# Cross-attention on one core: a new order of every engine's steps, with places of their own for the row sums' reciprocal, turn, store and load

## What was changed

All places are new, for every engine and every stage. Until now the reciprocal and the turn of a group's sums had no places of their own: they stood right behind the group's last turn of probabilities. Now `recip` and `sums_turn` have their own entries, as the sums' store and load already had. Work, tiles, semaphores and waits are the same. Of the tables, which are long, the diff shows the entries for the row sums and some beside them in the prologue (`pro`), the first batch and the last; `w_hi kv` and `w_lo kv` are shown by their first tile. The numbers of one stage count from that stage's start.

```diff
--- before.py
+++ after.py
...
     "pro": {
-        "x_lo C": (13.190, 13.627, 15.646, 18.300, 19.947, 21.525, 22.520, 22.612),
+        "x_lo C": (14.7558849, 17.6654059, 20.5735169, 26.3855307, 32.186396, 35.078578, 37.9653642, 40.8461651),
...
         "w_hi kv": (
-            (0.254, 9.476),
...
+            (15.5358626, 19.2731348),
...
         "w_lo kv": (
-            (-0.011, 13.186),
...
+            (23.4795238, 29.2859634),
...
     "first": {
-        "stack": (52.701, 77.364, 82.777, 111.918, 118.414, 153.577, 168.308, 197.908),
+        "stack": (54.5150407, 73.6708242, 87.1847657, 109.0389026, 119.2461472, 148.5753079, 169.0445682, 194.3863693),
...
+        "recip": (81.3960209, 108.9842953, 128.9219635, 153.0997313, 177.255953, 200.154589, 219.3957843, 241.2761491),
...
+        "sums_turn": (83.6671024, 109.7999261, 132.4545373, 157.4976114, 179.7523912, 201.8257905, 220.3129993, 244.2202125),
...
-        "sums_store": (80.5220, 102.3625, 127.6700, 146.7260, 172.2245, 198.4480, 214.5985, 239.4240),
+        "sums_store": (83.823229, 107.348923, 127.8289963, 157.1841415, 180.5021096, 200.20711, 220.6024075, 240.670254),
...
-        "sums_load": (82.7825, 105.3675, 134.3865, 160.1420, 191.6730, 203.6545, 224.3275, 240.6580),
+        "sums_load": (93.8941505, 112.4297927, 138.1919713, 165.687194, 188.3510055, 205.8408085, 227.1897842, 244.8699865),
...
-        "mask": (24.296, 24.711, 21.366, 23.287),
+        "mask": (36.2841748, 58.0654775, 15.5602893, 28.8099334),
...
     "last": {
+        "recip": (32.3881247, 51.6997789, 76.7428817, 101.121369, 132.8856749, 160.3794087, 183.3717146, 219.6738029),
...
+        "sums_turn": (35.2741284, 56.7392274, 77.8017888, 104.4686643, 136.4746725, 163.0385514, 188.4437674, 222.2459102),
...
-        "sums_store": (26.9840, 51.1965, 70.2605, 94.3720, 120.4400, 171.3695, 187.9545, 202.0840),
+        "sums_store": (24.7427135, 76.3205166, 96.130287, 132.8448319, 164.5922638, 204.030723, 257.7653396, 298.2608443),
...
-        "sums_load": (37.7795, 55.8090, 80.4040, 102.8245, 139.9075, 173.0025, 187.9546, 202.0841),
+        "sums_load": (36.6989048, 83.4628934, 107.1785486, 143.9921293, 169.1325647, 215.1176884, 270.9124186, 305.3094907),
...
-        "x_lo E": (61.290, 68.848, 98.394, 126.516, 148.242, 178.547, 194.028, 209.595),
+        "x_lo E": (84.747708, 98.6798559, 157.9539661, 213.9891144, 336.7783536, 632.0401974, 1039.7146022, 233.4646209),
...
         "w_load o": (
-            (38.060, 42.183),
-            (42.172, 49.481),
-            (59.947, 64.036),
-            (66.313, 66.804),
...
+            (38.8468694, 49.6174906),
+            (43.1463909, 62.7291691),
+            (64.9573034, 71.7097418),
+            (78.6795695, 81.0712315),
...
 
@@ -987,9 +995,7 @@
                 for n in range(PV_PARTS - 1):
                     put(at["pvp"][g][n], "pv", g, n)
                 put(at["pv"][g], "pv", g, PV_PARTS - 1)
-                put(at["turn"][g][3] + 0.001, "recip", g)
-                put(at["turn"][g][3] + 0.5, "sums_turn", g)
-                for what in ("sums_store", "sums_load", "v_load", "sel", "norm"):
+                for what in ("recip", "sums_turn", "sums_store", "sums_load", "v_load", "sel", "norm"):
                     put(at[what][g], what, g)
                 if kind != "last":
                     put(at["o_store"][g], "o_store", g)

```

More of the change, by code:

```diff
@@ L23 @@
     "pro": {
[8 rows of a table removed]
[8 rows of a table added]
         "mm kv": (
[4 rows of a table removed]
[4 rows of a table added]
         ),
         "w_load kv": (
[L39 to L42, removed]
+            (8., 13.8),
+            (19.3621102, 17.4617459),
+            (38.1425036, 43.6708293),
+            (30.6906807, 32.5612277),
         ),
         "w_hi kv": (
-            (0.254, 9.476),
-            (26.820, 27.674),
-            (46.657, 48.048),
-            (38.949, 39.940),
+            (15.5358626, 19.2731348),
+            (21.772019, 25.5333769),
+            (48.2457202, 50.7231343),
+            (39.4443239, 45.7476631),
@@ L49 @@
         ),
         "w_lo kv": (
-            (-0.011, 13.186),
-            (24.405, 25.436),
-            (47.052, 48.130),
-            (40.073, 41.150),
-        ),
[L56 to L59, removed]
+            (23.4795238, 29.2859634),
+            (43.7204203, 46.5876015),
+            (69.2494659, 72.0362709),
+            (57.9851196, 63.6362046),
+        ),
@@ L60 @@
+        "keep kv": (24.2782985, 38.1774126, 53.1750137, 49.4844273),
+        "hi kv": (30.5780889, 43.233839),
+        "lo kv": (49.4472156, 60.8106621),
+        "store kv": (34.425846, 41.8326861),
         "mm Q": (
-            (30.820, 32.580, 33.042, 33.504, 33.648, 34.428, 37.386, 38.682, 40.965, 41.309, 41.586, 41.629),
+            (32.902311, 33.7169334, 34.5192291, 35.3093686, 36.0875507, 36.8539996, 37.6089605, 38.3526964, 39.0854846, 39.8076135, 40.5193796, 41.2210846),
         ),
@@ L63 @@
         "w_load Q": (
-            (23.287, 24.722),
+            (21.2581391, 26.9291861),
         ),
         "w_hi Q": (
-            (32.104, 35.773),
+            (26.7923775, 34.3758245),
         ),
         "w_lo Q": (
-            (34.630, 38.930),
+            (52.2988077, 55.1419636),
         ),
[L72 to L77, removed]
+        "keep Q": (44.4907511,),
@@ L78 @@
+        "hi Q": (46.9966917,),
+        "lo Q": (66.4428352,),
+        "store Q": (49.132728,),
+        "v_turn": (None, None, 57.9552054, 52.0122806),
+        "v_store": (None, None, 68.5318506, 56.2983225),
     },
@@ L119 @@
+            (89.0542136, 97.8070147, 101.3927857, 104.8312464),
+            (113.0452047, 116.2880146, 122.0647121, 125.4530474),
+            (133.3450793, 138.7462753, 146.8633569, 148.6540442),
+            (159.2470762, 165.3279279, 169.6320718, 173.8892134),
+            (182.2254532, 185.4907038, 192.776562, 196.8490946),
+            (203.5117931, 207.8013813, 213.0781053, 216.6678939),
+            (224.0088059, 230.6139848, 233.4913068, 238.3411757),
         ),
         "pv_out": (
-            (88.499, 88.976, 92.985, 94.480),
@@ L138 @@
-        "mask": (24.296, 24.711, 21.366, 23.287),
[8 rows of a table removed]
+            (86.5010096, 87.3622148, 89.0690072, 93.2046221),
+            (111.1160563, 111.8790249, 114.1648395, 119.4653785),
+            (132.6793542, 133.3936823, 137.6600197, 139.7857764),
+            (154.8594454, 155.5883442, 160.7039908, 168.7767936),
+            (178.4168396, 179.1683048, 179.9217013, 187.5697344),
+            (204.3384999, 205.1459543, 212.340761, 217.7840728),
+            (227.4121298, 229.5556518, 230.9737657, 235.8855033),
@@ L175 @@
+            (154.7361697, 157.3531793),
+            (165.2064123, 173.0620017),
+            (178.2983941, 186.1470643),
+        ),
[4 rows of a table added]
         "mm q": (
             None,
[7 rows of a table removed]
[7 rows of a table added]
         ),
@@ L186 @@
             None,
-            (42.845, 46.949),
-            (52.434, 52.712),
-            (58.529, 60.846),
-            (68.136, 70.358),
-            (91.222, 92.261),
-            (102.368, 105.421),
-            (115.089, 122.108),
+            (47.3172274, 50.9322434),
+            (52.723642, 59.8248015),
+            (63.328195, 66.8020576),
+            (70.248654, 71.9597391),
+            (90.5406335, 95.5714318),
+            (102.2908278, 105.6613962),
+            (114.13099, 117.5391672),
         ),
@@ L196 @@
             None,
-            (49.173, 53.107),
-            (57.894, 64.469),
-            (70.346, 72.139),
-            (79.020, 86.938),
-            (106.881, 109.065),
-            (115.595, 117.656),
-            (125.756, 132.246),
+            (51.949074, 54.3858071),
+            (55.5879074, 60.3207818),
+            (69.223083, 74.3938073),
+            (85.6226733, 97.2081036),
+            (103.4488555, 105.7582065),
+            (115.6852846, 120.9678731),
+            (126.1607258, 128.3550575),
         ),
@@ L206 @@
             None,
-            (50.099, 56.183),
-            (57.313, 68.834),
-            (71.861, 72.646),
-            (74.217, 78.560),
-            (98.755, 103.586),
-            (107.060, 122.012),
-            (122.638, 133.081),
-        ),
[4 rows of a table removed]
+            (74.8129134, 77.5793766),
+            (80.3356985, 85.8282439),
+            (88.5547082, 91.2716609),
+            (96.687132, 102.0670871),
+            (107.4145521, 115.3799882),
+            (120.6634298, 123.295968),
+            (128.5540271, 131.1770726),
+        ),
[4 rows of a table added]
@@ L236 @@
+            (193.0731294, 201.1035398),
+            (209.9614451, 214.6933338),
+            (221.5606708, 225.9683631),
         ),
         "w_lo Q": (
-            (179.350, 184.439),
-            (193.032, 195.551),
-            (210.521, 211.432),
-            (224.028, 227.497),
-        ),
```

(332 more changed lines are left out.)

316 lines of the change are left out of this document (103 added, 213 removed), and 552 rows, old and new, of the table PLACES.

## What the kernel has to compute

```python
# 8 batches, 512 queries, 512 context rows, H = 1024, 32 query heads of 32, 8 key/value heads (4 queries' heads each)
q = hidden @ Wq + bq;  k = context @ Wk + bk;  v = context @ Wv + bv
scores = einsum('bkgld,bksd->bkgls', q, k) / sqrt(32) + mask
attn = softmax(scores, axis=-1)
out = einsum('bkgls,bksd->bkgld', attn, v) -> (b, l, H)
x = out @ Wo + bo + hidden
result = (x - mean(x)) * rsqrt(var(x) + 1e-6) * gamma + beta        # float32 throughout
```

## The kernel as it stood

| | before |
|---|---|
| time, median of 3 runs | 1725.74 us (1722.06 to 1733.64) |
| profiled execution: time, span | 1720.14 us, 1718.3 us |
| TensorE (PE) busy | 1578.8 us, 92% |
| VectorE (DVE) busy | 1457.2 us, 85% |
| ScalarE (ACT) busy | 1343.5 us, 78% |
| GpSimd (POOL) busy | 900.6 us, 52% |
| mean granted TensorE clock | 0.977 |
| DMA moved | 342.87 MB, mean 200 GB/s |

### Its profile

The page is one execution under the profiler, slowest core; times in us unless marked ns, Lnnn a source line. Parts: engine busy times, 40 slices in busy tenths (PEclk is TensorE's granted clock), DMA queues, the critical chain, the costliest instruction groups (busy, mean ns, idle before and its releaser), DMA issues. The chain is left out here.

```text
span 1718.3 us, 38272 instructions
## 1 busy us (share of the span) xinstructions
PE 1578.8 (92%) x13792; PEld 1083.3 (63%) x13792; DVE 1457.2 (85%) x2837; ACT 1343.5 (78%) x3122; POOL 900.6 (52%) x668
## 2 busy tenths in 40 slices
PE   5888778999899999999999999999999999998986
PEld 3555445666567666676666676676666766666654
DVE  4588779888878998899988899799988999786986
ACT  4577667877888698887988789786998879785794
POOL 6325323445755268444775358453684447655373
PEclk9899989999999999999999999999999999999998
DMA  9886777667785778947787488857788486875532
GB/s 223 221 220 181 204 191 190 176 181 182 216 245 172 173 206 258 274 132 194 211 288 207 135 206 229 269 171 174 208 253 271 139 196 201 276 212 163 129 101 105
DMA packets 377917, 342.87 MB, mean 200 GB/s; under 512 B 158080, under 2 KB 260480, under 8 KB 377728
## 3 DMA queue, kind: packets, MB, share of 16 engines
q1 hardware_dynamic: 373952, 339.88, 71.1%
q10 hardware_dynamic: 3776, 0.54, 0.3%
HBM read 262.15 MB, written 84.41 MB: 202 GB/s over the span
## 5 line engine op out<-in xcount | busy, mean ns | idle before, releaser
L1889 PE MATMUL bank<-ring_hi,w_sb 128*128 128x512 f32 x2368 | 790.4, 400 | 36.4 <-issue 14.9
L1670 ACT ACTIVATE probs<-probs,shift 128x512 f32<-128x512 f32 x1024 | 731.3, 720 | 50.2 <-DVE shift L1768 49.4
L1768 DVE CUSTOM_DVE_ANT_0 probs<-bank,mask_l 128x512 f32<-128x512 f32 x1024 | 653.4, 679 | 108.5 <-PE bank L1948 88.5
L1566 POOL TENSOR_TENSOR w_sb<-w_raw,w_sb 128x512 fp32r<-128x512 f32 x320 | 413.0, 1297 | 585.1 <-ACT w_sb L1627 584.7
L1784 DVE STREAM_TRANSPOSE turned_p<-probs 128x2048 f32<-128x2048 f32 x256 | 588.5, 2303 | 75.4 <-ACT probs L1670 65.1
L1889 PEld LDWEIGHTS bank<-ring_hi,w_sb 128*128 128x128 f32 x2368 | 446.6, 190 | 176.9 <-issue 58.5
L1889 PE MATMUL bank<-ring_lo,w_sb 128*128 128x512 f32 x1184 | 469.5, 397 | 0.0
L1948 PE MATMUL bank<-k_stack,q_stack 96*128 96x512 f32 x1024 | 354.7, 416 | 43.6 <-DMA q_stack<-q_hi_d 28.9
L1968 PE MATMUL bank<-turned_p,v_all 32*32 32x512 f32 x8192 | 295.8, 612 | 22.6 <-issue 13.8
L1948 PEld LDWEIGHTS bank<-k_stack,q_stack 96*128 96x128 f32 x1024 | 190.1, 191 | 176.0 <-issue 55.9
L1627 ACT ACTIVATE w_sb<-w_raw 128x512 fp32r<-128x512 f32 x320 | 198.2, 627 | 84.9 <-DMA w_raw<-in_L_xattn_Wq_dram 26.1
(11 more groups left out here) (73 smaller groups left out, 826.4 us busy)
## 6 DMA issues: line engine op xcount, KB each, us to landing
w_raw<-w_d SPq DMA_DIRECT2D x144, 256.0 KB, 4.0
q_stack<-q_hi_d SPq DMA_DIRECT2D x128, 256.0 KB, 4.3
w_raw<-in_L_xattn_Wo_dram SPq DMA_DIRECT2D x128, 256.0 KB, 3.2
q_hi_d<-part_hi SPq DMA_DIRECT2D x64, 256.0 KB, 3.2
q_lo_d<-part SPq DMA_DIRECT2D x64, 256.0 KB, 3.6
q_stack<-q_lo_d SPq DMA_DIRECT2D x64, 256.0 KB, 4.0
v_all<-v_d SPq DMA_DIRECT2D x256, 64.0 KB, 2.5
o_sb<-r_d SPq DMA_DIRECT2D x256, 64.0 KB, 2.5
```

The source lines that it names most:

```text
L1566: nc.gpsimd.tensor_tensor(w_sb[:, n % NW, 1, :, :], w_raw[:, n % NW, 1, :, :], w_sb[:, n % NW, 0, :, :].bitcast(F32), ALU.subtract).then_i ...
L1670: nc.scalar.activation(probs[:, st % 2, h, :], probs[:, st % 2, h, :], ACT.Exp, scale=-1.0, bias=shift[:, g % 2, i:i + 1], accum_out=sums[ ...
L1768: nc.vector.tensor_tensor_reduce(out=probs[:, st % 2, h, :], in0=S_ps[h][:, :], in1=mask_l[:, lb, :], scale=-1.0, scalar=HIGHEST, op0=ALU. ...
L1889: mm = nc.tensor.matmul(C[c][:, :], w_sb[:, n_w, (1, 0, 0)[third], d % 4, :], (hi, lo, hi)[third], start=(n == 0), stop=(n == 23))
```

## Timing with the edit

Faster: a run takes 3.4% less time than it did.

| | before | after |
|---|---|---|
| time, median of 4 runs each | 1727.49 us | 1668.33 us (1665.42 to 1670.44) |
| ratio of times | | 0.9655, 95% interval 0.9618 to 0.9693 |
| span of the profiled execution | 1718.3 us | 1663.1 us |
| TensorE busy, idle in the span | 1578.8, 139.5 us | 1560.9, 102.2 us |
| mean granted TensorE clock | 0.977 | 0.982 |

A forecast was written before the change was run, and what follows sets the result against it. The prediction took TensorE to bound the kernel, busy in 92% of the span. Its sum was 1725.7 - 7.5 - 10 - 5 + 3 = 1706 us, range 1680 to 1738.

The forecast's parts named there:

- The row sums' own steps: Reciprocal and turn of each group's sums on VectorE: their new places move 27 us in all and remove none.
- The blocked queue in the last batch: Last batch, DMA queue: third Wo tile's weight load put ahead of group 1's sums load, about -7.5 us.
- The middle batches: Middle batches, DMA queue: another -5 us from short queue waits, an estimate.
- only TensorE's gaps can be won: Whole kernel: TensorE is busy in 92% of the span, so only its gaps can be won.
- Prologue and first batch: Prologue: TensorE's first wait longer, +3 us; first batch: queue unblocked, half of the query-stack waits won, -10 us.
- The way to the other side: Late sums block VectorE's maxima; 4 us landings in 8 groups, about 1745 us; slower by over 1%: 0.22.

## Review

### Why the prediction was right in its direction and wrong in its size

**Main cause.** The gain of 59 us comes from orders of all engines and of the DMA queue that were changed together. Marked by the start of the turn of each batch's last sums on VectorE, 7.3 us of the 55.2 us between the two traces lie in the prologue and the first batch, 27.4 us in the next six batches and 20.0 us in the last. With the new order of every engine in the third to the last batch alone, and the old one ahead of it, the kernel took 1690.75 us against 1721.14 us (ratio 0.9797, 0.9746 to 0.9848), and four batches inside took 782.15 us, where the old order took 801.40 us. With TensorE's new order in these middle batches and all else old it took 1835.46 us, and with TensorE's old order in the new kernel 1823.4 us: each is over 100 us slower than the kernel before, 1721.11 us beside them. So TensorE's list does not hold the gain, nor do all the other lists together without it; an engine's order is worth what the others deliver at that moment. The new order of the queue alone, or of VectorE, ScalarE or GpSimd alone, was not run, so how the gain divides among these lists stays open.

**The row sums' own steps.** The prediction held that new places for reciprocal and turn move 27 us of VectorE's work and gain nothing. That was right as far as can be told: with the two put back behind the last turn of probabilities, and all else new, the ratio to the kernel before was 0.9652 (0.9631 to 0.9673), with the whole change 0.9655 (0.9618 to 0.9693).

**The blocked queue in the last batch, forecast -7.5 us.** Here the mechanism held. In the trace before, the queue stood 9.7 us ahead of a load of sums until GpSimd had made a low part, and the weights behind it were late. With this one load moved behind those weights, and nothing else, the ratio was 0.9947 (0.9915 to 0.9979), some 9 us (4 to 15); in the new kernel the queue's wait is 1.3 us. The wait also cost clock, by the windows view of the kernel before:

```profile
1550.00:1555.00 5.00, 0.00 (x0) 0.00 (x0) 1.23 (x5) 0.82 (x2) 0.11 (x1) 0.82 0.93 261
1555.00:1560.00 5.00, 3.70 (x11) 3.05 (x12) 1.12 (x2) 4.37 (x11) 2.51 (x3) 0.50 0.96 318
1560.00:1565.00 5.00, 5.00 (x26) 4.10 (x25) 3.58 (x6) 1.84 (x6) 4.85 (x3) 1.00 0.36 106
```

TensorE ran no matmul in the first window, so that the lower clock lengthened none there, and had a granted clock of 0.50, that is 1.2 of 2.4 GHz, in the next; of the 3.70 us for which it was busy there the clock took half, an estimated 1.9 us. The Trainium skill, page "TensorE: Matmul & The Clock Gate", Part 1, says that the throttled clock is the default and that activity releases it; these rows agree, with 0.50 behind the window without a matmul and 1.00 in the window after that. On the queue, the page "DMA: Bandwidth & Descriptors" of the Trainium skill, section "Anatomy of one DMA — SWDGE (gpsimd) path", says that DMA engines do not wait on semaphores and that a wait happens on the issuing sequencer ahead of dispatch; the trace agrees, with 9.7 us in which that queue issued nothing.

The term was too small for the batch, though: between the turn of the seventh batch's last sums and that of the eighth's it fell from 205.4 to 185.4 us, 20.0 us. With the whole new order in the last batch alone the kernel gained 15 us (ratio 0.9913, 0.9882 to 0.9944), some 6 us more than with the one load moved, though the two intervals overlap; in the traces the rest of the 20 us came only with new batches ahead of it.

**The middle batches, forecast -5 us in all.** This is the step that failed: the prediction held that only TensorE's gaps can be won, and put the middle batches at 5 us of short queue waits. From the last group of the first batch to that of the seventh the new kernel's lead grew from 7.3 to 34.7 us, 27.4 us. Over four of these batches TensorE's idle time fell from 25.3 to 14.8 us, by twice the whole term. Busy time, which the prediction took as fixed, fell as much, from 776.11 to 765.92 us. Counted in the two traces from each matmul's start to the next one's, or to its own end, the projections' matmuls took 454.6 us before and 446.1 us after, the scores' 137.7 and 134.6 us, those with V 140.3 and 142.0 us.

Two single steps were tried as the cause, and both fell. Drawing lone projection steps together left the busy time at 775.54 us and the ratio at 0.9987 (0.9962 to 1.0011). Moving two stack loads ahead in the queue took the wait for them from 12.7 to 0.8 us and left the ratio at 0.9991 (0.9961 to 1.0022), as 5.4 us of waiting for weights came up in their place. Which steps of the new order free the busy time is open. An estimated 3 us of it are the clock, which in the kernel before fell to 0.53 and 0.78 in the two 5 us windows from 1075 us, with TensorE busy for 4.16 and 5.00 us of them; no 5 us window of the new kernel's four batches is below 0.99.

**Prologue and first batch, forecast +3 and -10 us.** The sum came out at -7.3 us, near the forecast -7, but by luck, as both parts were larger. At the turn of the first group's sums the new kernel was 8.0 us behind. TensorE's first wait was 1.2 us longer (17.5 instead of 16.3 us) where 3 us were forecast; in all it waited 30.2 us for weights in the first 236 us, where the kernel before has 17.0 us for the context's low part and 2.5 us for weights. In the rest of the batch, up to the turn of the last group's sums, the new kernel made up 15.3 us. The windows view of this stretch, and two of TensorE's waits there, before and after:

```profile
80.80:269.50 188.70, 154.88 (x1369) 98.41 (x1368) 149.22 (x290) 132.46 (x318) 65.93 (x52) 0.91 0.77 203
PE bank L1889 <- POOL ring_lo L1581: 8.4, 4, 3.4
PE bank L1948 <- DMA q_stack<-q_hi_d: 6.1, 2, 4.6
```

```profile
88.80:262.20 173.40, 152.46 (x1439) 98.04 (x1411) 151.61 (x301) 133.69 (x324) 66.06 (x52) 0.96 0.80 208
PE bank L1895 <- POOL ring_lo L1587: 0.8, 1, 0.8
PE bank L1954 <- DMA q_stack<-q_hi_d: 0.6, 1, 0.6
```

TensorE's idle time fell from 33.8 to 20.9 us, and the granted clock rose from 0.91 to 0.96. The wait for the query stack, from which the 10 us were taken, gave 5.5 us; the wait for GpSimd's low part, 7.6 us less, was not forecast. The reason that the prediction gave for its 10 us, a queue blocked by a load of sums right behind its store, is not in the trace before: from 60 to 270 us the queue waited 3.5 us in all, none of it ahead of a load of sums, and one to ten other steps stood between the store and the load of each group. Adding the stack's 10.4 us in weight loads to its 9.4 us in matmuls also counted the same two waits twice. No run separates the steps of the 15.3 us.

**The way to the other side.** The prediction feared sums that arrive late and hold up VectorE's normalisation. In the new kernel VectorE waited 4.9 us in all for a load of sums, 3.8 us before. The price was also added up wrongly: eight landings of 4 us on top of 1706 us are 1738 us, not about 1745, and the median landing of such a load was 2.5 us before and 2.8 us after. Late deliveries to TensorE came where orders don't fit: with TensorE's new order alone, its waits in four middle batches grew from 12.7 to 36.1 us for the query stack and from 5.0 to 25.1 us for VectorE's maxima.

**Seams.** The gains of the batches do not simply add up. The new third batch took 204.9 us behind an old second batch, 192.7 us behind a new one; all old, it was 195.4 us. Steps of neighbouring batches share the engines' lists, and a seam between two orders cost some 12 us there and 11 us in the last batch (198.7 against 187.9 us), by one trace of each kernel. The batch ahead of a seam moves too: the old second took 213.4 us instead of 209.0, but the old seventh 199.1 instead of 203.9, so that the second seam cost less than the last batch alone shows.

### What to carry to other kernels

Where several engines work through fixed lists, judge a new order as a whole: in a batch of some 200 us that looks full at 97% busy, an order of all engines made together still gained 5 us a batch, and one engine's part of it alone lost over 20 us a batch. A single in-order DMA queue is read for the wait that holds it: a load that waits for another engine belongs behind the loads that don't, if these are wanted first; here one such move gave some 9 us (4 to 15). When one named wait is taken away, look at what comes up in its place before its microseconds are counted.

### What the runs showed that was not expected

TensorE's busy time is no constant of the work. The same 13792 matmuls were 1578.8 us of busy time in the old order and 1560.9 us in the new. Over four batches with nearly the same matmuls it was 776.11 and 765.92 us, a difference of which only some 3 us are the clock. The ends of pipelined matmuls are modelled in this profile, so what shows as busy can hold short waits. With TensorE's new order among old ones it was 811.82 us at a clock of 0.96:

```profile
675.78:1577.74 901.96, 811.82 (x6912) 552.59 (x6912) 721.43 (x1409) 666.86 (x1557) 449.69 (x328) 0.96 0.67 188
```

These four batches took 100.6 us longer than in the old order: 64.8 us are idle time (25.3 to 90.1 us) and 35.7 us busy time. The granted clock stood at its lower level, 1.2 GHz, for 75.1 us in all, and TensorE was busy in 71.8 of them; half of that, 36 us, is about what the busy time is longer. One of these places, in 5 us windows:

```profile
715.00:720.00 5.00, 0.92 (x5) 0.42 (x3) 4.55 (x10) 5.00 (x14) 1.29 (x2) 1.00 0.89 252
720.00:725.00 5.00, 4.38 (x15) 2.08 (x16) 2.74 (x5) 2.02 (x6) 1.26 (x1) 0.66 0.91 359
725.00:730.00 5.00, 5.00 (x24) 4.14 (x23) 3.43 (x7) 2.62 (x6) 0.21 (x1) 1.00 0.17 53
```

TensorE was busy for 0.92 us of the first window, and the clock fell in the next: the waits of a badly fitting order are paid a second time, in the clock behind them.
